# One transformer block in f32: softmax over pairs of banks in a ring of three, most column sums by GpSimd

### What does this kernel compute?

```python
# x: (1, 2048, 256); 16 heads of 128; feed-forward 256 -> 1024 -> 256
def attn(x, w_qkv, w_o):
    q, k, v = split_heads(einsum('bsh,hf->bsf', x, w_qkv))
    scores = einsum('bhqd,bhkd->bhqk', q, k) / sqrt(128)
    probs = softmax(scores, axis=-1)
    # k stands on both sides: probs are summed over the queries,
    # and each row of v is scaled by its column's sum
    values = einsum('bhqk,bhkd->bhkd', probs, v)
    return merge_heads(values) @ w_o

def ffn(x, w1, b1, w2, b2):
    # ternary(w) = clip(round(w / max(mean|w|, 1e-8)), -1, 1)
    w1q, w2q = (w + (ternary(w) - w) for w in (w1, w2))
    return gelu(x @ w1q.T + b1) @ w2q.T + b2

x = x + layernorm(attn(layernorm(x), w_qkv, w_o))
out = x + layernorm(ffn(layernorm(x), w1, b1, w2, b2))
```

### What was edited?

A unit's scores are two pairs of banks. Six banks of PSUM are a ring of three pairs, in which the next unit's first pair takes the free one and its second pair the one that the exponentials of this unit's first pair leave; one maximum and one exponential work on a pair, 1024 columns. The exponentials go into six buffers instead of two. Thirteen units are scaled in place by ScalarE (the first into the sum) and added by GpSimd, three are summed by TensorE in slot 1 of the next head together with the joined sum, in a pair of the ring. In the last head it is nine units and seven. ScalarE makes the high parts of queries and keys, which VectorE made. GpSimd quantises all eight pieces behind the additions of the last head. Buffers of the feed-forward share their memory with those of the attention.

```diff
-    EARLY = 1
-    PIECE_ORDER = [FFN_PIECES + i for i in range(EARLY)] + list(range(FFN_PIECES)) \
-        + [FFN_PIECES + i for i in range(EARLY, FFN_PIECES)]
+    PIECE_ORDER = list(range(2 * FFN_PIECES))
...
-    BY_POOL = list(range(1, UNITS - 2, 2))
-    ADDS = len(BY_POOL) - 1
-    SHARED = [u for u in BY_POOL if u % 4 == 1]
-    ACT_KEYS = (BANKS - 1) * BANK
-    PE_SUMS = UNITS - len(BY_POOL) + 1
+    PAIR = 2 * BANK
+    PAIRS = 3
+    SUM_SLOT, TURN_SLOT = 1, 2
+    BUF = [0, 1, 2, 3, 4, 5, 0, 1, 2, 3, 4, 0, 1, 2, 3, 5]
+    BUFS = 6
+    SCALED = 13
+    SCALED_LAST = 9
+    ADDS = SCALED - 1
+    BY_PE = list(range(SCALED, UNITS))
+    BY_PE_LAST = list(range(SCALED_LAST, UNITS))
+    RING = 8
+    def ring_pair(r, j):
+        return (2 * r + j + (1 if r > SUM_SLOT else 0)) % PAIRS
+    SUM_PAIR = (2 * SUM_SLOT + 2) % PAIRS
+    def before_in_buffer(r):
+        for d in range(1, UNITS + 1):
+            if BUF[(r - d) % UNITS] == BUF[r]:
+                return (r - d) % UNITS, r - d < 0
...
-            def weigh_bank(h, u):
-                i = BY_POOL.index(u)
-                pool.wait_ge(rinv_ready, UNITS * h + (u + 1))
-                if i == 0:
-                    need(pool, c_added, PE_SUMS * h)
-                elif i > 1:
-                    pool.wait_ge(weighted_added, ADDS * h + (i - 1))
-                pool.tensor_tensor((weighted if i else weighted_sum)[:, ACT_KEYS:TOKENS], probs[:, u % 2, ACT_KEYS:TOKENS],
-                                   rinv[:, u % 2:u % 2 + 1].broadcast_to([P, TOKENS - ACT_KEYS]),
-                                   ALU.mult).then_inc(bank_weighted, 1)
-            def head(h, par, last_but_one=False):
-                weigh_bank(h, BY_POOL[0])
-                for i in range(1, len(BY_POOL)):
-                    if BY_POOL[i] in SHARED:
-                        weigh_bank(h, BY_POOL[i])
-                        pool.wait_ge(bank_weighted, len(SHARED) * h + SHARED.index(BY_POOL[i]) + 1)
-                    elif i == 1:
-                        pool.wait_ge(bank_weighted, len(SHARED) * h + 1)
-                    pool.wait_ge(weighted_ready, len(BY_POOL) * h + (i + 1))
-                    if i > 1:
-                        pool.wait_ge(weighted_added, ADDS * h + (i - 1))
-                    pool.tensor_tensor(weighted_sum[:, :], weighted[:, :], weighted_sum[:, :],
-                                       ALU.add).then_inc(weighted_added, 1)
-                    if BY_POOL[i] == 3 and not (isinstance(h, int) and h == 0):
-                        pool.wait_ge(c_added, PE_SUMS * h)
+            def add_scaled(h, u):
+                pool.wait_ge(probs_scaled, SCALED * h + u + 1)
+                need(pool, weighted_added, ADDS * h + u - 1)
+                pool.tensor_tensor(weighted_sum[:, :], probs[:, BUF[u], :], weighted_sum[:, :],
+                                   ALU.add).then_inc(weighted_added, 1)
+            def head(h, par, last_but_one=False, last=False):
+                for u in range(1, SCALED_LAST if last else SCALED):
+                    add_scaled(h, u)
+                    if u == 2 and not (isinstance(h, int) and h == 0):
+                        pool.wait_ge(c_added, h)
                         split_value_output(h, par)
-                    if BY_POOL[i] == 9 and not last_but_one:
+                    if u == 8 and not (last_but_one or last):
                         pool.wait_ge(q_ready, 4 * h + 4)
                         split_query_key(h + 2, par)
-                    if last_but_one and i in (2, 4):
-                        quantise(0, (i // 2 - 1) * CHUNK, (i // 2) * CHUNK)
             head(0, 0)
             head(1, 1)
             with pool.Fori(1, HEADS // 2 - 1) as it:
                 head(2 * it, 0)
                 head(2 * it + 1, 1)
+            head(LAST - 1, 0, last_but_one=True)
+            head(LAST, 1, last=True)
             pool.wait_ge(thresholds, 3)
-            head(LAST - 1, 0, last_but_one=True)
-            pool.wait_ge(c_added, PE_SUMS * LAST)
-            split_value_output(LAST, LAST % 2)
-            pool.wait_ge(s_ready, BANKS * UNITS * LAST)
-            for i in range(EARLY, 2 * FFN_PIECES):
+            pool.wait_ge(s_ready, 2 * UNITS * LAST)
+            for i in range(2 * FFN_PIECES):
                 quantise(i)
...
-            def scores(h, par, r, bank):
-                n = UNITS * h + r
+            def scores(h, par, r, j):
+                if r == SUM_SLOT + 2 and j == 0 and not (isinstance(h, int) and h == 0):
+                    pe.wait_ge(c_col_done, h)
+                else:
+                    need(pe, exp_done, 2 * UNITS * h + 2 * r + j - (1 if r == SUM_SLOT + 1 else 2))
...
-                ks = slice(bank * BANK, (bank + 1) * BANK)
                 q = (r // 4) % 2
-                product(ps_s[:, score_bank(r, bank), :], [(q_hi[:, q, qs], q_lo[:, q, qs], k_hi[:, par, ks], k_lo[:, par, ks])])\
-                    .then_inc(s_ready, 1)
-            def sums_over_queries(n, u, stop=False):
-                pe.wait_ge(rinv_ready, n + 1)
+                for bank in range(2):
+                    ks = slice((2 * j + bank) * BANK, (2 * j + bank + 1) * BANK)
+                    ins = product(ps_s[:, 2 * ring_pair(r, j) + bank, :],
+                                  [(q_hi[:, q, qs], q_lo[:, q, qs], k_hi[:, par, ks], k_lo[:, par, ks])])
+                ins.then_inc(s_ready, 1)
+            def sum_rows(bank, column, rows, start, stop):
                 for b in range(BANKS):
-                    ins = pe.matmul(ps_c[32 * b:32 * b + 1, :], rinv[:, u % 2:u % 2 + 1],
-                                    probs[:, u % 2, b * BANK:(b + 1) * BANK], start=u == 0, stop=stop)
-                ins.then_inc(c_added, 1)
-            def sums_of_weighted(h):
-                pe.wait_ge(weighted_added, ADDS * (h + 1))
-                for b in range(BANKS):
-                    ins = pe.matmul(ps_c[32 * b:32 * b + 1, :], ones[:, 0:1], weighted_sum[:, b * BANK:(b + 1) * BANK],
-                                    start=False, stop=True)
+                    ins = pe.matmul(bank[32 * b:32 * b + 1, :], column, rows[:, b * BANK:(b + 1) * BANK],
+                                    start=start, stop=stop)
+                return ins
+            def sum_scaled(h, bank, start, stop=False):
+                pe.wait_ge(weighted_added, ADDS * h + (SCALED_LAST if isinstance(h, int) and h == LAST else SCALED) - 1)
+                return sum_rows(bank, ones[:, 0:1], weighted_sum, start, stop).then_inc(weighted_read, 1)
+            def sum_unit(h, u, bank, start, stop=False):
+                pe.wait_ge(rinv_ready, UNITS * h + u + 1)
+                return sum_rows(bank, rinv[:, u % RING:u % RING + 1], probs[:, BUF[u], :], start, stop)
+            def column_sums(h):
+                pe.wait_ge(exp_done, 2 * UNITS * (h + 1) + 2)
+                sum_scaled(h, sum_bank, True)
+                for u in BY_PE:
+                    ins = sum_unit(h, u, sum_bank, False, u == BY_PE[-1])
                 ins.then_inc(c_added, 1)
...
-                    pe.wait_ge(c_col_done, h)
-                for bank in range(BANKS):
-                    scores(h, par, r, bank)
+                c = r // 4
+                for j in range(2):
...
+                if r == SUM_SLOT and not h0:
+                    column_sums(h - 1)
+                if r == TURN_SLOT and not h0:
+                    turn_columns(h - 1)
...
-                if r == 3 and not h0:
-                    turn_columns(h - 1)
...
-                if not (h0 and r == 0) and (last or r - 1 not in BY_POOL):
-                    sums_over_queries(n - 1, (r - 1) % UNITS)
-                if r == 0 and not h0:
-                    sums_of_weighted(h - 1)
+                if last and r - 2 in BY_PE_LAST:
+                    if r - 2 == BY_PE_LAST[0]:
+                        pe.wait_ge(q_lo_done, 4 * HEADS)
+                    sum_unit(h, r - 2, ps_x[:, X_KEYS, :], r - 2 == BY_PE_LAST[0]).then_inc(c_added, 1)
...
             pe.wait_ge(y_used, YS * LAST - 1)
             output(YS - 1, (LAST - 1) % 2, ps_x[:, X_ROWS, :])
-            sums_over_queries(UNITS * HEADS - 1, UNITS - 1, stop=True)
+            for u in BY_PE_LAST[-2:]:
+                sum_unit(LAST, u, ps_x[:, X_KEYS, :], False).then_inc(c_added, 1)
+            sum_scaled(LAST, ps_x[:, X_KEYS, :], False, stop=True)
             last_values(0)
             turn_columns(LAST)
...
-            pe.wait_ge(piece_done, EARLY + FFN_PIECES)
+            pe.wait_ge(piece_done, FFN_PIECES)
             up(0)
...
-            def exp_unit(n, r):
-                act.wait_ge(max_ready, n + 1)
-                for b in (1, 2, 3, 0):
-                    act.activation(probs[:, r % 2, b * BANK:(b + 1) * BANK], ps_s[:, score_bank(r, b), :], ACT.Exp,
+            def buffer_free(h, r, last):
+                u, of_previous = before_in_buffer(r)
+                if of_previous and isinstance(h, int) and h == 0:
```

(163 more changed lines are left out.)

12 lines of the change are left out of this document (1 added, 11 removed).

### Where does the old version spend its time?

One profiled execution on the slowest core, in us unless ns is written; L12 is line 12 of the kernel. 1 busy time (PEld: TensorE's weight loads), 2 busy tenths in 40 slices (PEclk: granted clock), 3 DMA queues, 4 the chain that ended last, 5 costly groups with the idle time before them and its releaser, 6 DMA issues.

```text
span 1441.6 us, 23518 instructions
## 1 busy us (share of the span) xinstructions
PE 1384.1 (96%) x7282; PEld 1016.5 (71%) x7282; DVE 1193.5 (83%) x2661; ACT 983.5 (68%) x2336; POOL 689.0 (48%) x354
## 2 busy tenths in 40 slices
PE   5999999999999999999999999999999999997998
PEld 4667777676767677776777677776777777665988
DVE  7988888887888888887888788887888888777863
ACT  3787867776777777685768677685768777553442
POOL 4363526263544535262544535262544548891543
PEclk9999999999999999999999999999999999998999
DMA  2100000000000000000000000000000000010001
GB/s 99 59 8 8 8 4 12 1 15 3 8 9 8 10 8 8 1 15 3 8 9 9 10 8 8 1 15 3 8 8 9 1 23 8 20 47 15 23 16 37
DMA packets 16052, 20.81 MB, mean 14 GB/s; under 512 B 1440, under 2 KB 11808, under 8 KB 15904
## 3 DMA queue, kind: packets, MB, share of 16 engines
q1 hardware_dynamic: 15904, 19.01, 4.2%
HBM read 16.91 MB, written 2.10 MB: 13 GB/s over the span
## 4 chain that ended last, share of the span: by engine, by line
PE 89%; DVE 6%; ACT 2%; issue 2%; POOL 1%; DMA 1%; SPq 0%; POOLq 0%; ACTq 0%; DVEq 0%
PE ps_s L468 53%; PE ps_x L468 24%; PE ps_c L525 10%; DVE qmax L926 2%; ACT probs L738 2%; PE ps_c L533 1%; PE ps_s L558 1%; DVE stats L837 1%; DMA acc<-in_x 1%; DVE tmp L849 0%; POOL rstd L306 0%; ACT weighted L750 0%; POOL hid_lo L443 0%; DVE probs L849 0%; PE ps_s L492 0%
## 5 line engine op out<-in xcount | busy, mean ns | idle before, releaser
L738 ACT ACTIVATE probs<-ps_s,negmax 128x512 f32<-128x512 f32 x1024 | 689.9, 686 | 349.4 <-DVE negmax L930 339.8
L926 DVE TENSOR_REDUCE qmax<-ps_s 128x1 f32<-128x512 f32 x1024 | 693.1, 689 | 154.9 <-PE ps_s L468 151.0
L392 POOL TENSOR_TENSOR weighted_sum<-weighted,weighted_sum 128x2048 f32<-128x2048 f32 x90 | 414.7, 4608 | 405.7 <-ACT weighted L750 383.2
L468 PE MATMUL ps_s<-k_hi,q_hi 128*128 128x512 f32 x1024 | 422.5, 413 | 14.6 <-ACT probs L738 14.4
L468 PE MATMUL ps_s<-k_hi,q_lo 128*128 128x512 f32 x1024 | 404.4, 395 | 0.0
L468 PE MATMUL ps_s<-k_lo,q_hi 128*128 128x512 f32 x1024 | 403.0, 394 | 0.0
L468 PEld LDWEIGHTS ps_s<-k_hi,q_hi 128*128 128x128 f32 x1024 | 193.5, 189 | 202.3 <-ACT probs L738 90.0
L468 PEld LDWEIGHTS ps_s<-k_hi,q_lo 128*128 128x128 f32 x1024 | 194.0, 189 | 44.5
L468 PEld LDWEIGHTS ps_s<-k_lo,q_hi 128*128 128x128 f32 x1024 | 194.6, 190 | 27.9
L738 ACT ACTIVATION_READ_ACCUMULATOR probs<-ps_s,negmax 128x1 f32 x1024 | 207.4, 203 | 0.0
L525 PE MATMUL ps_c<-probs,rinv 128*1 128x512 f32 x1208 | 156.9, 591 | 5.8 <-DVE rinv L938 5.8
(11 more groups left out here) (124 smaller groups left out, 1792.8 us busy)
## 6 DMA issues: line engine op xcount, KB each, us to landing
wqk_raw<-in_w_qk SPq DMA_DIRECT2D x16, 256.0 KB, 2.6
ffn_raw<-in_w SPq DMA_DIRECT2D x16, 256.0 KB, 3.1
acc<-in_x SPq DMA_DIRECT2D x4, 512.0 KB, 6.1
wv_raw<-in_w_v SPq DMA_DIRECT2D x16, 128.0 KB, 2.0
wo_raw<-in_w_o SPq DMA_DIRECT2D x16, 128.0 KB, 2.0
x_stage<-in_x SPq DMA_DIRECT2D x4, 512.0 KB, 4.5
out<-acc SPq DMA_DIRECT2D x8, 256.0 KB, 2.1
b<-in_b SPq DMA_DIRECT2D x1, 128.0 KB, 6.8
```

The lines of the kernel that those rows point to most:

```text
L392: pool.tensor_tensor(weighted_sum[:, :], weighted[:, :], weighted_sum[:, :], ALU.add).then_inc(weighted_added, 1)
L468: ins = pe.matmul(ps, a, b, start=first and i == 0, stop=last and i == n - 1)
L738: act.activation(probs[:, r % 2, b * BANK:(b + 1) * BANK], ps_s[:, score_bank(r, b), :], ACT.Exp, bias=negmax[:, r % 2:r % 2 + 1], scale=1 ...
L926: dve.tensor_reduce(qmax[:, r % 2, bank:bank + 1], ps_s[:, score_bank(r, bank), :], AX_X, ALU.max).then_inc(qmax_done, 1)
```

### How long did it take before?

| | |
|---|---|
| median of 3 runs | 1439.34 us (1438.25 to 1442.63) |
| span of the profiled execution | 1441.6 us |
| TensorE busy | 1384.1 us, 96% |
| VectorE busy | 1193.5 us, 83% |
| ScalarE busy | 983.5 us, 68% |
| GpSimd busy | 689.0 us, 48% |
| chain that ended last | TensorE 89%, VectorE 6%, ScalarE 2% |
| 1060.0 to 1139.5 us, TensorE and ScalarE busy | 79.50 and 59.53 us |
| start of the same split of weights in two heads | 1099.15 and 1177.78 us |
| starts of three score matmuls in a row | 706.94, 707.16, 707.39 us |

### What happened to the run time?

Change in run time: +1.6%.

The changed kernel takes 1462.75 us (1461.09 to 1463.5) against 1439.57 us before, a ratio of 1.0159 (95% interval 1.0144 to 1.0175): slower by 23 us. The profiled execution spans 1459.3 us, 17.7 us more than the one before. In the two later rounds of runs the kernel before took 1441.53 and 1438.75 us, so a difference between runs of two rounds is good to about 3 us.

A forecast was written before the change was run, and what follows sets the result against it. TensorE was taken to bound the kernel. The last head's start, 1223 less 15 times 2 us, plus 137 to the first deviation and 127 behind it gave 1457 us; forecast 1458 us, 1415 to 1490.

The forecast's parts named there:

- What the change took away: TensorE: 98 unit column sums of 1.04 us leave it, about 100 us of its work.
- the 1340 us named as the time with nothing new to wait for: Whole kernel: the time would be near 1340 us if the sums left TensorE and nothing new had to be waited for.
- The main cause: the end: Last head: eight additions, then eight pieces on GpSimd, put the first deviation at 137 us, not 91; feed-forward waits some 45 us.
- The ring: Attention slots: the second pair waits for the previous unit's first exponential; round 4.5 us, ScalarE 4.6; gain 0 to 3 us a head.
- The estimates of the wide operations: Ring's round: a maximum over 1024 columns takes 1.2 us, an exponential of 1024 with its read 1.2 us.
- The three terms named for ScalarE: ScalarE's work in a slot: two exponentials 2.1, a scaling 1.80, a split copy 0.61, given as 4.6 us.
- the sum of 1457 us: Whole kernel: last head begins at 1223 less 15 times 2 us, plus 137, plus 127 behind the deviation.
- The assumed 2 us a head: Heads before the last: each saves 2 us, counted 15 times, within a stated gain of 0 to 3 us a head.
- The strongest way to the other side: Attention slots: hand-overs overlap better, slots fall to 4.3 us, a head to 74 us; 1418 us in all; faster had 0.24.

### Why was the prediction right, and where its terms were off?

The forecast was slower, at 1458 us within 1415 to 1490; the kernel took 1462.75 us.

**What the change took away.** The claim was that 98 column sums of about 1.04 us leave TensorE, which bounds the kernel. TensorE's busy time fell by 88 us (1384.1 to 1295.9). With the exponentials' ring, ScalarE's scaling and GpSimd's quantising all relieved at once, by cuts that leave part of the work out, the kernel took 1326.6 us, some 13 us under the 1340 us named as the time with nothing new to wait for. These cuts leave out work of other engines and none of TensorE's. So the gain was there, and was given back at two places.

**The main cause: the end.** The claim was that GpSimd, with eight additions and then eight pieces of 9.5 us to quantise in the last head, makes its first deviation 137 us after that head begins, and that the feed-forward waits about 45 us. Measured: 138.0 us (1195.7 to 1333.7), and VectorE waited 47.4 us. With the pieces only split, two operations instead of seven, the kernel took 1415.4 us, 47 us less; with two pieces moved into GpSimd's idle stretch before the last head and nothing left out, 1445.6 us, 17 us less. Without this wait the change would have been faster by 1.8%. It turned an engine that was 48% busy, and whose work nobody waited for long, into the one that held the end.

**The ring.** The claim was that the second pair of a unit waits for the first exponential of the unit before, a round of 4.5 us, that ScalarE's own work of 4.6 us ties with it, and that these and not TensorE's 4.1 and 3.4 us set most slots. The trace has 4.41 us for the round (4.48 to 4.50 in most heads), 4.55 to 4.57 for ScalarE and 4.82 where TensorE has most to do. That both hold, and one behind the other, is shown by cuts that leave work out: with half of each maximum the kernel took 1411.3 us (51 less), with a quarter of each scaling 1450.8 us (12 less), with both 1378.8 us (84 less, more than their sum of 63). With both, the slots fell to 4.82, 4.08 and 3.9 us.

The estimates of the wide operations held: 1223 ns for the maximum of 1024 columns (1.2 us estimated), 1118 ns for the exponential, 1.21 us with its read (1.2). For the latter, the Trainium skill, "ScalarE: Activation LUTs", section "What ACT_TABLE_LOAD costs", has an activation with a pointer bias at about 280 ns and 0.833 ns an element; by an estimate from these figures that makes 1133 ns here. The trace agrees, within 15 ns. The scaling was taken at 1.80 us, the mean of its group before; it took 2.02. The group mixed two sizes, 1536 columns at 1.58 us and 2048 at 2.02, under the name of the larger. The three terms named for ScalarE (2.1, 1.80 and 0.61) also add up to 4.51 us and not to the 4.6 that was used. Measured from start to start, the two exponentials take 2.20, the split copy 0.47 and the scaling 1.90 us, together 4.57; the copy and the scaling each count for 0.11 to 0.12 us less than they last, since the next instruction starts before they end. So ScalarE's slot came out as forecast because these errors cancelled.

**Terms that were off, and cancelled in part.** The sum took the last head to begin at 1223 us in the kernel before; its scores begin at 1216.5, so the distance from there to the first deviation was 98 us and not 91. The saving over the fifteen heads was taken as 30 us; it was 20.8 (the last head's scores now begin at 1195.7). The first put the start 6.5 us too late and the second took off 9.2 us too much. It is in part luck, then, that the sum of 1457 us met the profiled span of 1459.3 so closely.

The assumed 2 us a head also hides three things.

Nine of the fourteen heads from the third unit of head 1 to that of the last saved only 1.3 us each, from 78.5 to 77.3. The other five, where the loop over pairs of heads starts again, saved 4.7 each: TensorE had stood still there for 2.7 to 3.2 us in the kernel before. The prediction had no term for that, and took 78.6 us as the length of every head, where the average was 80.2.

The first head lost: the third unit of head 1 started its exponential at 126.3 us instead of 115.1. The prediction had no term for this either. Of these 11.2 us, 9.5 lie in the sixteen slots of head 0, four of which took 7.35, 7.27, 5.67 and 5.49 us where the others took 4.4 to 4.6; TensorE stood still for 2.75 and 4.24 us (in the kernel before it has no stop over 0.5 us in head 0). Behind the second stop its matmuls started 0.43 us apart instead of 0.23 for some five us, and the granted clock from 96 to 106 us was 0.66. With half of each maximum the third unit of head 1 started at 117.1 us, with a quarter of each scaling besides at 115.1, so the same two cuts take this loss away too.

At the second stop the maxima came late. VectorE made the threshold of the quantisation, an operation on 128x2, ahead of two of them, and it took 4.41 us. In the timelines of VectorE and GpSimd:

```profile
91.51 4.41 DVE L900 TENSOR_SCALAR half_scale<-scale 128x2 f32<-128x2 f32 x1
```

```profile
91.26 4.63 POOL L382 TENSOR_TENSOR weighted_sum<-probs,weighted_sum 128x2048 f32<-128x2048 f32 x1
```

It began 0.25 us behind an addition on GpSimd and ended with it. In the kernel before it began inside a GpSimd operation of 1.04 us and took 0.73 us, and with half of each maximum it began inside one of 1.29 us and took 1.20 us. Each time both ended within 0.05 us of each other. So the 4.41 us seem to be a price of the added work on GpSimd; that the one operation waits for the other is read from these ends and was not tested apart.

**The strongest way to the other side** was slots of 4.3 us and 1418 us in all. Most slots were at 4.41 to 4.57, so it didn't come about. With half of each maximum a head came close to it, 74.7 us, and the time was 1411 us.

### What carries over to other kernels?

Before work is moved to an engine with idle time, list what that engine does last, and what waits for it: a busy share of 48% said nothing about the end, where the queue order decided 47 us. In a ring of buffers, add up the full round (fill, reduce, hand over, empty) and hold it against each engine's work for a slot; where the round and a second engine are within a few per cent of each other, relieving one of them alone pays less than its share: here 51 and 12 us apart, and 84 together. And take the length of a loop's step over the whole loop: read at one place a head was 78.6 us, the average was 80.2.

### What did the runs show of the hardware?

The change in both ties paid more than the sum of the changes in each: 84 us against 51 and 12.

The same operation of VectorE on 128x2 took 4.41 us where it began beside an addition of 128x2048 on GpSimd, and 0.73 and 1.20 us where it began beside operations of 1.04 and 1.29 us; it ended with them each time.

An addition of 128x2048 in f32 by GpSimd took 4616 ns with GpSimd 74% busy and 4608 ns at 48%. The Trainium skill, "GPSIMD Engine Reference", section "3.1 Elementwise — side-by-side cycle accounting", has 4497 ns for it; the trace is 3% above.

TensorE's granted clock in the wait at the end of the changed kernel, by windows (us, busy of TensorE, its weight loads, VectorE, ScalarE and GpSimd, clock, DMA share, GB/s):

```profile
1286.00:1300.00 14.00, 1.68 (x12) 1.48 (x12) 1.44 (x2) 0.00 (x0) 13.14 (x11) 0.76 0.11 37
1300.00:1333.00 33.00, 0.00 (x0) 0.00 (x0) 0.00 (x0) 0.00 (x0) 30.96 (x26) 0.50 0.15 48
...
1340.00:1350.00 10.00, 8.54 (x48) 7.68 (x49) 9.22 (x29) 4.83 (x9) 1.76 (x2) 0.77 0.16 54
1350.00:1459.00 109.00, 96.36 (x790) 94.80 (x788) 69.25 (x168) 44.61 (x83) 48.85 (x29) 0.99 0.08 25
```

It is at the lower level, 1.2 GHz, while the engine does nothing, and back at 2.4 GHz soon after it works again; the long wait added nothing behind itself, since the part from the deviation to the end took 125.6 us against 127.2 before. The kernel before had a slow stretch there too, behind a much shorter stop (from 1314 to 1321 us TensorE was busy for 1.70 of 7 us):

```profile
1321.00:1331.00 10.00, 9.13 (x38) 8.09 (x39) 9.12 (x29) 3.91 (x6) 1.42 (x2) 0.54 0.15 53
```

The Trainium skill, "TensorE: Matmul & The Clock Gate", section "What's actually happening", has the slower state as the one of an idle array, released by activity. The trace agrees: 0.50 from 1300 to 1340 us with no matmul, 0.99 from 1350 us on.
